# Moving chunks of dense expert weights behind the scores, by way of other PSUM banks, and behind the attention's output product

**Profile.** How to read it: one execution, slowest core, us unless ns; L and a number is a source line. 1 busy time by engine, 2 the same in 40 slices (tenths; PEclk the granted TensorE clock), 3 DMA queues, 4 the chain that set the end, 5 groups by cost and what they waited for, 6 DMA issues and landing times.

```text
span 1113.4 us, 20965 instructions
## 1 busy us (share of the span) xinstructions
PE 933.3 (84%) x6426; PEld 727.9 (65%) x6426; DVE 892.9 (80%) x4728; ACT 556.8 (50%) x1434; POOL 782.0 (70%) x787
## 2 busy tenths in 40 slices
PE   7786647799977799997789997769897779998898
PEld 5443335578774667784577875558775557876698
DVE  2794958789887969887959877969978878978986
ACT  2113435557364546455456555446635555735674
POOL 1277777777777777776777775777776777777740
PEclk9897769699988789998769997969998869999999
DMA  2033344478754378764368774358874347876596
GB/s 97 24 104 108 103 126 134 125 251 283 234 169 150 107 232 290 233 199 143 106 204 292 231 236 130 106 159 270 269 251 149 98 129 248 274 240 219 167 345 219
DMA packets 98690, 207.46 MB, mean 186 GB/s; under 512 B 19473, under 2 KB 24338, under 8 KB 98578
## 3 DMA queue, kind: packets, MB, share of 16 engines
q0 software_dynamic: 36864, 100.71, 30.6%
q1 hardware_dynamic: 61138, 105.15, 27.8%
q10 hardware_dynamic: 576, 0.26, 0.1%
HBM read 204.87 MB, written 1.18 MB: 185 GB/s over the span
## 4 chain that ended last, share of the span: by engine, by line
PE 51%; DVE 31%; issue 7%; ACT 6%; POOL 4%; DMA 1%; DVEq 0%; ACTq 0%
PE X L1070 15%; PE ACC L1023 10%; PE X L1059 7%; PE A L1044 7%; DVE stage L763 5%; DVE top_i L697 5%; POOL rows L425 4%; DVE gd L774 4%; DVE stage L762 4%; DVE top L694 3%; PE B L1132 3%; PE A L1151 2%; DVE rows L668 2%; ACT gd L478 2%; ACT stage L488 1%
## 5 line engine op out<-in xcount | busy, mean ns | idle before, releaser
L425 POOL DMA_INDIRECT rows<-in_table,idx x768 | 776.8, 1011 | 285.8 <-issue 230.8
L469 ACT ACTIVATE rows<-rows,vals 128x128 f32<-128x128 f32 x768 | 233.4, 391 | 9.8 <-DVE vals L676 9.8
L1044 PE MATMUL A<-stage 64*128 64x128 f32 x1536 | 145.0, 349 | 97.0 <-issue 65.8
L1059 PE MATMUL X<-q2Td,stage 128*128 128x128 f32 x1536 | 196.5, 286 | 20.6 <-ACT stage L488 20.5
L1059 PEld LDWEIGHTS X<-q2Td,stage 128*128 128x128 f32 x1536 | 187.9, 197 | 32.4 <-issue 28.7
L1044 PEld LDWEIGHTS A<-stage 64*128 64x128 f32 x1536 | 127.7, 247 | 116.9 <-issue 80.3
L668 DVE CUSTOM_DVE_ANT_0 rows<-rows,qin 128x128 f32<-128x128 f32 x768 | 167.1, 283 | 25.6 <-DMA rows<-in_table,idx 25.6
L478 ACT COPY gd<-A 128x512 f32<-128x512 f32 x192 | 102.5, 590 | 155.9 <-PE A L1044 155.4
L1070 PEld LDWEIGHTS X<-stage,gd 128*128 128x128 f32 x1536 | 174.6, 192 | 4.8 <-issue 4.8
L1070 PE MATMUL X<-stage,gd 128*128 128x128 f32 x1536 | 176.6, 275 | 0.0
L1023 PE MATMUL ACC<-rows,ident 128*128 128x512 f32 x352 | 176.2, 642 | 0.0
(11 more groups left out here) (148 smaller groups left out, 801.5 us busy)
## 6 DMA issues: line engine op xcount, KB each, us to landing
stage<-in_down_t SPq DMA_DIRECT2D x192, 256.0 KB
stage<-in_up_t SPq DMA_DIRECT2D x192, 256.0 KB
rows<-in_table,idx POOLq DMA_INDIRECT x768
h<-in_txt SPq DMA_DIRECT2D x16, 64.0 KB, 3.1
gd<-in_patches SPq DMA_DIRECT2D x1, 768.0 KB
out<-res SPq DMA_DIRECT2D x10, 64.0 KB
gd<-in_wq_ffn SPq DMA_DIRECT2D x1, 512.0 KB, 6.3
gd<-in_keys SPq DMA_DIRECT2D x1, 512.0 KB, 6.8
```

Of the source, the lines that this page charges most:

```text
L425: nc.gpsimd.indirect_dma_start(rows[:, k, :], None, table, bass.IndirectOffsetOnAxis(ap=idx[:, j, k:k + 1], axis=0)).then_inc(s_rows[c], 16)
L469: ins = nc.scalar.activation(up, up, ACT.Copy, scale=vals[:, k:k + 1])
L1044: last = mm(A[:, 2 * (s % 2) + h, n * P:(n + 1) * P], hot_i[r, buf, n, :], hot_w[r, buf, n, :], start=True, stop=True)
L1059: last = mm(X[:, s % 2, n * P:(n + 1) * P], w[:, n, :], q2Td[:], start=True, stop=True)
```

**Starting point.**

| what | value |
|---|---|
| median of 3 runs | 1117.63 us (1116.55 to 1117.7) |
| profiled execution | 1115.16 us, span 1113.4 us |
| TensorE matmul, busy | 933.3 us (84%) |
| VectorE busy | 892.9 us (80%) |
| ScalarE busy | 556.8 us (50%) |
| GpSimd busy | 782.0 us (70%) |
| chain that ended last | TensorE 51%, VectorE 31%, issue 7%, ScalarE 6%, GpSimd 4% |

**Computes.**

```python
def ffn(queries, Wq, bq, keys, w_down_embed, w_up_embed):   # 2304 tokens x 128
    qh = q_tok @ Wq.T + bq                                  # 8 heads, two halves of 64
    sub_scores = einsum('nhcf,hcef->nhce', qh, keys)        # 128 keys a half
    s, idx = top_k(sub_scores, 8)
    # the 64 sums of the two halves' best; the best 8 of those name 8 of 128*128 experts
    best_s, best_pos = top_k(all_scores, 8)
    x = gelu(einsum('nd,nhkd->nhk', q_tok, w_down_embed[indices]))
    vals = x * softmax(best_s)
    return einsum('nhk,nhkd->nd', vals, w_up_embed[indices])

h = concatenate([patches(x), txt], axis=1)
h = h + attention(layernorm(h))     # 8 heads, weights 1 + s + s*s/2, causal
h = h + ffn(layernorm(h), ...)
```

**Change tried.** The first gathered step now takes 6 chunks before the search's scores and 6 behind them (8 and 4 before); chunks 6 and 7 go through the banks X, which are idle then, one after the other, so that they needn't wait for the search to release A. In the second gathered step the chunks 14 and 15 are taken at place 2, behind the attention's output product, and no longer at place 1. One product, one gelu and one weighing go to a later place. In the first gathered step the pieces of place 4 come ahead of the row sum on TensorE, and in the middle of the scaling of 16 rows on ScalarE (`between`). The tail of the last group uses the same `weights`, so its chunks 6 and 7 also go through X.

```diff
-        WEIGHTS = [[2, 2, 2, 2, 0, 1, 2, 1], [2, 2, 0, 0, 0, 0, 0, 0]]
+        WEIGHTS = [[2, 2, 2, 0, 1, 2, 2, 1], [2, 0, 2, 0, 0, 0, 0, 0]]
+
+        VIA_X = range(6, 8)
         HOTS = [[2, 3, 3, 0, 2, 2, 0, 0], [3, 1, 0, 0, 0, 0, 0, 0]]
-        PRODUCTS = [[0, 0, 0, 0, 0, 0, 0, 2], [0, 1, 6, 2, 9, 4, 3, 5]]
-        GELUS = [0, 3, 6, 2, 9, 4, 3, 5]
-        WEIGHED = [0, 2, 7, 0, 6, 6, 5, 6]
+        PRODUCTS = [[0, 0, 0, 0, 0, 0, 0, 2], [0, 1, 5, 2, 10, 4, 3, 5]]
+        GELUS = [0, 3, 5, 2, 10, 4, 3, 5]
+        WEIGHED = [0, 0, 8, 0, 7, 6, 5, 6]
         SUM = [5, 4, 5, 0, 7, 0, 2, 9]
+        def weight_bank(s, h):
+            return X[:, h, :] if s in VIA_X else A[:, 2 * (s % 2) + h, :]
...
@@ copy_weights (ScalarE)
                         ins = nc.scalar.copy(gd_h[:, :, h, CP * s:CP * s + CP],
-                                             A[:, 2 * (s % 2) + h, :].rearrange("p (n j) -> p j n", n=CP))
+                                             weight_bank(s, h).rearrange("p (n j) -> p j n", n=CP))
...
@@ step (ScalarE)
                 work(3)
-                if three[1]:
+                if between:
+                    scale_up(three[1][0], three[1][2], 0, CH // 2)
+                    work(4)
+                    scale_up(three[1][0], three[1][2], CH // 2)
+                elif three[1]:
                     scale_up(three[1][0], three[1][2])
                 if three[2]:
                     gelu(three[2][0], three[2][2])
-                work(4)
+                if not between:
+                    work(4)
...
@@ weights (TensorE)
-                    if s >= 2:
+                    if s == VIA_X[0]:
+                        if i > 0:
+                            pe.wait_ge(s_resd, i)
+                    elif s in VIA_X:
+                        pe.wait_ge(s_wgt, i * CHUNKS + s)
+                    elif s >= 2:
                         pe.wait_ge(s_wgt, i * CHUNKS + (s - 1))
...
-                            last = mm(A[:, 2 * (s % 2) + h, n * P:(n + 1) * P], hot_i[r, buf, n, :],
+                            last = mm(weight_bank(s, h)[:, n * P:(n + 1) * P], hot_i[r, buf, n, :],
...
@@ products (TensorE)
-                    elif i > 0:
-                        pe.wait_ge(s_resd, i)
+                    else:
+                        pe.wait_ge(s_wgt, i * CHUNKS + VIA_X[-1] + 1)
...
@@ gathered_step (TensorE)
-                front = spread(weights, i, counts, start)
...
                 def work(place):
-                    if counts[place]:
-                        if place < 4:
-                            pe.wait_ge(s_sq, f + 1)
-                        else:
+                    if counts[place] and place < 4:
+                        pe.wait_ge(s_sq, f + 1)
+                    first = start + sum(counts[:place])
+                    for s in range(first, first + counts[place]):
+                        if place >= 4 and s not in VIA_X:
                             pe.wait_ge(s_topk, f + 1)
-                    front(place)
+                        weights(i, [s])
                     back(place)
```

More of the change, by code:

```diff
@@ L517, in project, with step @@
                 nc.scalar.copy(va[:, :, 0:DH], B[:, 0:P].rearrange("p (h j) -> p h j", j=DH)).then_inc(s_v, 1)
-            def step(f, three, patch=None, dense=None, work=nothing, ahead=None):
+            def step(f, three, patch=None, dense=None, work=nothing, ahead=None, between=False):
                 act.wait_ge(s_s_p, f + 1)
@@ L593, in gathered_step @@
                 three = dotted(i, j)
-                step(f, three, work=work, ahead=(f + 1, None, f - 1))
+                step(f, three, work=work, ahead=(f + 1, None, f - 1), between=j == 0)
             def fold(c):
@@ L1097, in project, with step @@
                 last.then_inc(s_v_p, 1)
-            def step(f, t, three, work, patch=None, dense=None, ahead=None, before_output=None, wgt=None):
+            def step(f, t, three, work, patch=None, dense=None, ahead=None, before_output=None, wgt=None, between=False):
                 if patch != 0:
@@ L1180, in gathered_step @@
                 counts, start = WEIGHTS[j], j * sum(WEIGHTS[0])
-                front = spread(weights, i, counts, start)
                 back = spread(products, i, PRODUCTS[j], j * sum(PRODUCTS[0]))
                 def work(place):
-                    if counts[place]:
-                        if place < 4:
-                            pe.wait_ge(s_sq, f + 1)
-                        else:
+                    if counts[place] and place < 4:
[3 more added lines that the diff above has]
+                        if place >= 4 and s not in VIA_X:
                             pe.wait_ge(s_topk, f + 1)
-                    front(place)
+                        weights(i, [s])
                     back(place)
                 at = i * CHUNKS + start
-                step(f, tile(i, j), summed(i, j), work, ahead=(f + 1,), wgt=(at, at + sum(counts[:4])),
+                step(f, tile(i, j), summed(i, j), work, ahead=(f + 1,), wgt=(at, at + sum(counts[:4])), between=j == 0,
                      before_output=(lambda: pe.wait_ge(s_scal, i + 1)) if j == 0 else None)
```

**After the run.** The kernel now needs 1.5% less time.

The changed kernel takes 1099.2 us (median of 4 runs, 1096.1 to 1103.6) against 1117.1 us before: ratio 0.985, 95% interval 0.983 to 0.987, or 17.9 us less. The profiled execution took 1103.59 us (span 1101.8 us), the longest of the four, and that of the kernel before 1115.16 us, its shortest, so times read from the two traces differ by 11.6 us in all.

What follows compares the result with a forecast made beforehand. Bound by a chain across TensorE, ScalarE and VectorE, GpSimd's gathers close behind; 2.2 plus 2.1 us made 4.3 us a group, 21 us over five, 14 us net after losses: 1103 us, between 1092 and 1114.

Steps and rivals of the forecast that it cites:

- The first term: First gathered step of each group: two pair copies leave the path between transposed queries and scores, gaining 2.2 us a group.
- The second term: Second gathered step: output's product starts 6 us earlier with chunks 14 and 15 behind it, leaving 2.1 us a group.
- The discount: Over all five groups, a third of the summed gain lost to GpSimd's gathers and new waits, leaving 14 us net.
- The other side: Gathered steps: chunks 14, 15 return in full, X pair delays chunk 7; 1 us a group lost, 1123 us (slower 0.08).

**Why the prediction was right in its time and wrong in one of its two terms.**

The forecast was 1103 us, between 1092 and 1114, and faster; 1099.2 us was measured, against 1117.1 us before. The time and the direction were right. The sum behind them held one right term, one wrong one, and a discount with the wrong reason, so that the time came out right in part by luck.

**The main cause.** In the first gathered step of each group two pair copies by ScalarE stood between the transposed queries and the search's scores. With the two chunks taken through the idle banks X behind the scores, the copies leave that path. With only the first gathered step changed the kernel took 1100.4 us: 16.7 of the 17.9 us. The moved pieces of place 4 (`between`) are part of that and were not tried apart.

**The first term, right, though the part gave more.** The prediction read 2.2 us a group from the two copies (518.12 to 520.29 us). The trace after shows the scores 0.40 us behind the start of the queries' copy, where it had been 2.66 us: 2.26 us. Over five groups that is 11.3 us, and with only the first step changed the kernel took 16.7 us less. The traces of that kernel and the kernel before differ by 13.2 us, and 11.1 us of these lie on the ways that end with the first step's search, so the term has its size; what the rest is made of stays open. A faster clock of TensorE was not seen to shorten this way. With only the first step changed the row sum ahead of the scores took 3.60 us at a granted clock of 1.00 in four of five groups, where in four groups before it took 4.8 to 5.4 us (5.30 us at a mean of 0.67 in the group read). But something further ahead was slow in those groups, and the scores began 80.6 us after the previous search in three of them, against 80.1 us in the group with the slow row sum. The Trainium skill's page "TensorE: Matmul & The Clock Gate" (Part 1) names two states of the clock gate, 1.2 and 2.4 GHz, which follow how busy TensorE has been recently; the stretches agree, with granted clocks of 0.50 and 1.00, if a mean such as 0.67 is a mix of the two.

**The second term, wrong.** The prediction said that the output's product in the second gathered step would start 6 us earlier and that 2.1 us a group would remain of it. It did start 5.6 us earlier in the group read. What remained was 0.3 us a group in the changed kernel, and with only the second gathered step changed the kernel took 1112.2 us, 4.8 us less than before. The step that failed was to cost the return of chunks 14 and 15 behind the row sum by their own durations alone. Slices 5 to 7 of the down table are loaded only when chunk 15 is done, because the one-hots lie in the same buffer (by the code's indices, under slices 6 and 7). Chunk 15 ended 21.0 us after the first step's indices before and 28.2 us after the change, the load then took 5.26 us, and TensorE's products waited 10.4 us over the span for tables for which they had waited not at all. With room for two more pieces, so that the first eight slices load early, the changed kernel took 1090.6 us, 8.6 us less, and the second step ended 2.7 us sooner a group; the same room in the kernel before changed nothing (1117.3 us). So the wait cost the change 8.6 of the 26.5 us that it could have given, about a third, and the change made the wait. With the tables free the second step takes 63.8 us a group, 2.9 us less than the 66.7 us before and more than the predicted 2.1 us: the rest of the working for this term was near enough. Place and release of a buffer were both in the code to be read, in SyncE's wait for the chunks; the prediction followed only the engines that compute.

The Trainium skill's page "Perfetto Trace Analysis" ("Optimization Strategy") says that the same gap repeating on an engine that should be kept full can mean that there isn't enough on-chip memory for the next tile. The trace agrees: TensorE's wait for the table came back in each of the five groups, 10.4 us in all, and was gone with two more pieces of the buffer, 4 KB per partition.

**The discount, right in size only by chance.** A third of the gain was to be lost to GpSimd's gathers and to new waits, since GpSimd waited for row sums only 5.1 us in a period of 174 us. The gathers did not take it: the changed kernel still had 7.1 us of such waits, and its period of 171.4 us is above the 168.3 us that 128 gathers need. The new wait, of TensorE for the table, took it. The two parts alone, 16.7 and 4.8 us, add up to 21.5 us, close to the 21 us ahead of the discount, but the prediction had put some 11 us on each, so that closeness is chance too. The reading of the gathers itself was sound: with the table loads set free the period is 169.1 us, the waits for row sums are down to 2.1 us, and VectorE begins to wait for gathered rows.

**The other side did not come.** The slower case was that chunks 14 and 15 return in full and that the single pair of banks X holds up chunk 7. TensorE's wait at a chunk through X for ScalarE's copy was 1.3 us in the whole span, and GpSimd's waits for row sums fell from 19.6 to 7.1 us.

**What to carry to other kernels.**

When a piece of work is moved later, follow not only what waits for its result but also what waits for the memory that it reads: here a load that shared a buffer with the one-hots gave back most of what the move had won. A copy that stood between an operand that was ready and the product that wanted it was worth its full duration here (2.3 us a group for copies of 2.2 us), and idle banks elsewhere took it off that path. And when a sum of two terms comes out about right, run each part alone; here one part alone gave 16.7 of the 17.9 us.

**What the runs showed that was not expected.**

The changed kernel's scores ran at two speeds. In the first and the fifth group the eight score products of the first gathered step, which take 3.70 us in the other three, took 5.4 us. Stretches around the scores in the first group and in the third (us, TensorE busy with instructions, granted clock, DMA share, GB/s):

```profile
165.00:170.00 5.00, 3.37 (x36) 1.00 1.00 357
170.00:175.50 5.50, 5.50 (x10) 0.69 0.41 120
...
509.00:513.80 4.80, 3.45 (x36) 1.00 0.82 298
513.80:517.50 3.70, 3.69 (x10) 1.00 0.39 111
```

Ahead of both the clock was at 1.00 and TensorE busy about as much, 3.37 of 5.00 us and 3.45 of 4.80 us; behind the first it fell, to a mean of 0.69, which cost nearly 2 us on the chain, against the 2.3 us that the step gains. But in these two groups the row sum ahead of the scores had taken 3.60 us, and 5.0 to 5.4 us in the other three: from the output's product to the end of the scores it is 13.5 us in the first group and 13.2 us in the third. So the same loss came later, and not in addition. Setting the tables free brought the runs closer together, 1089.9 to 1090.9 us against 1096.1 to 1103.6 us; why was not tried.
